# Attention's score products over 128 rows instead of 65

## The diff under test

`pass1` and `scores` read all 128 rows of their tiles instead of 65. The memset of ones in the key tile covers rows 64 to 127, and that of zeros in the query tile as well; row 64 of the query tile is then overwritten by the maxima as before. Rows 65 to 127 add zero times one to every product.

```diff
@@ pass1 (TensorE)
-                      AB.q65[b][hh][0:65, qt * 128:(qt + 1) * 128],
-                      AB.k65[b][hh][0:65, kq * 512:(kq + 1) * 512],
+                      AB.q65[b][hh][:, qt * 128:(qt + 1) * 128],
+                      AB.k65[b][hh][:, kq * 512:(kq + 1) * 512],
@@ scores (TensorE)
-                              AB.k65[b][hh][0:65, kt * 128:(kt + 1) * 128],
-                              AB.q65[b][hh][0:65, qb * 512:(qb + 1) * 512],
+                              AB.k65[b][hh][:, kt * 128:(kt + 1) * 128],
+                              AB.q65[b][hh][:, qb * 512:(qb + 1) * 512],
@@ attn_dve, ahead of the loop
-                dve.memset(AB.k65[b][hh][64:65, :], 1.0
+                dve.memset(AB.k65[b][hh][64:128, :], 1.0
@@ shift_rows (GpSimd)
-                pool.memset(AB.q65[t % 3][hh][64:65, :], 0.0
+                pool.memset(AB.q65[t % 3][hh][64:128, :], 0.0
```

## The program it belongs to

```python
x = x + 0.5 * _L0_ffn_ref(_layernorm(x), ...)
x = x + _L0_attn_ref(_layernorm(x), W_qkv, W_o, b_o)     # the change is here
x = x + 0.5 * _L0_ffn_ref(_layernorm(x), ...)
x = x + 0.5 * _L1_ffn_ref(...); x = x + _L1_attn_ref(...); x = x + 0.5 * _L1_ffn_ref(...)

def _L0_attn_ref(x, W_qkv, W_o, b_o):
    q, k, v = jnp.split(x @ W_qkv.T, 3, axis=-1)          # then split in 16 heads
    scores = jnp.einsum('bhqd,bhkd->bhqk', q, k) * scale
    weights = jax.nn.softmax(scores, axis=-1)
    out = jnp.einsum('bhqk,bhkd->bhqd', weights, v)
    return out.reshape(B, C, E) @ W_o.T + b_o
```

## Baseline

| | before |
|---|---|
| time, median of 3 runs (lowest to highest) | 3235.37 us (3235.2 to 3241.37) |
| profiled execution: its own time / span of its slowest core | 3242.79 us / 3241.3 us |
| spans of the 8 cores | 3202.4 to 3241.3 us |
| TensorE products busy | 2685.5 us, 83% |
| VectorE busy | 2003.6 us, 62% |
| ScalarE busy | 1669.8 us, 52% |
| mean granted TensorE clock of the 8 cores | 0.898 to 0.910 |
| attention's `pass1` products, first to last start | 924.5 to 1862.3 us |
| attention's `scores` products, first to last start | 1027.1 to 1944.3 us |

### One profiled run, no edit

One profiled execution on the slowest core, in us unless ns is written; L12 is line 12 of the kernel. 1 busy time (PEld: TensorE's weight loads), 2 busy tenths in 40 slices (PEclk: granted clock), 3 DMA queues, 4 the chain that ended last, 5 costly groups with the idle time before them and its releaser, 6 DMA issues.

```text
span 3241.3 us, 40411 instructions; the slowest of 8 cores (3202.4 to 3241.3 us)
## 1 busy us (share of the span) xinstructions
PE 2685.5 (83%) x11618; PEld 1144.4 (35%) x11618; DVE 2003.6 (62%) x2809; ACT 1669.8 (52%) x2015; POOL 415.8 (13%) x434
## 2 busy tenths in 40 slices
PE   1554758889379999999999987569889899989999
PEld 0221323334134434443343323234334344344443
DVE  3485948783567777777775505688697613543444
ACT  3875856562413666666664483357565524324331
POOL 0000011203310001100000010000201231421211
PEclk9876979999789989999895599789999999999999
DMA  7452463424611011101010044212424590300011
GB/s 244 137 161 88 132 198 90 117 63 136 162 20 20 16 22 30 31 11 30 24 24 4 7 118 119 92 50 72 134 66 124 116 248 4 53 1 1 1 43 62
DMA packets 150002, 248.70 MB, mean 77 GB/s; under 512 B 35296, under 2 KB 71456, under 8 KB 149792
## 3 DMA queue, kind: packets, MB, share of 16 engines
q1 hardware_dynamic: 110304, 189.27, 19.4%
q0 software_dynamic: 39488, 56.84, 8.2%
HBM read 210.16 MB, written 42.11 MB: 78 GB/s over the span
## 4 chain that ended last, share of the span: by engine, by line
PE 56%; DVE 17%; issue 11%; ACT 9%; DMA 6%; POOL 1%; DVEq 0%; SPq 0%; ACTq 0%; POOLq 0%
PE aups L1908 8%; PE fb L970 7%; PE apps L1961 7%; PE asps L1947 7%; PE fb L2578 6%; PE fb L905 4%; PE ajps L1880 3%; DVE fbig L1149 3%; DVE facc L1166 2%; DVE fy L1239 2%; DVE amx L2062 2%; PE fb L2709 2%; ACT fbig L1438 2%; PE asps L1928 2%; PE fb L2561 2%
## 5 line engine op out<-in xcount | busy, mean ns | idle before, releaser
L2062 DVE TENSOR_REDUCE amx<-aups 128x1 f32<-128x512 f32 x1024 | 663.0, 686 | 272.4 <-PE aups L1908 270.2
L2205 ACT ACTIVATE aet<-asps 128x1024 bf16<-128x1024 f32 x512 | 521.1, 1023 | 314.4 <-PE asps L1947 311.1
L905 PE MATMUL fb<-fxsc,fw1r 128*128 128x512 bf16 x2048 | 517.2, 399 | 99.0 <-DVE fbig L1154 51.8
L970 PE MATMUL fb<-fbig 128*128 128x512 bf16 x2048 | 507.4, 396 | 73.3 <-DVE fbig L1137 44.2
L1908 PE MATMUL aups<-ahd 65*128 65x512 bf16 x1024 | 383.9, 420 | 25.2 <-DMA ahd<-aqkb 11.3
L1961 PE MATMUL apps<-aet,avt 128*65 128x512 bf16 x1024 | 345.9, 422 | 19.9 <-ACT aet L2205 14.1
L1947 PE MATMUL asps<-ahd 65*128 65x512 bf16 x1024 | 343.6, 421 | 0.1
L905 PEld LDWEIGHTS fb<-fxsc,fw1r 128*128 128x128 fp8e4 x2048 | 201.6, 101 | 359.9 <-issue 158.1
L970 PEld LDWEIGHTS fb<-fbig 128*128 128x128 fp8e4 x2048 | 203.9, 101 | 340.1 <-issue 123.8
L1149 DVE SCALAR_TENSOR_TENSOR fbig<-fb,cw2sb,fbig 128x511 f32<-128x511 f32 x256 | 190.6, 744 | 81.4 <-ACT fbig L1438 80.4
L1438 ACT ACTIVATE fbig<-fb,cbsb,cw2sb 128x512 f32<-128x512 f32 x256 | 192.0, 767 | 56.2 <-PE fb L905 56.0
(11 more groups left out here) (257 smaller groups left out, 3010.6 us busy)
## 6 DMA issues: line engine op xcount, KB each, us to landing
fw1r<-wq SPq DMA_DIRECT2D x224, 128.0 KB, 2.1
fbig<-wq SPq DMA_DIRECT2D x112, 256.0 KB, 3.2
fw2f<-w2h SPq DMA_DIRECT2D x32, 512.0 KB, 4.0
fw2f<-w2h SPq DMA_DIRECT2D x64, 256.0 KB, 3.1
fbig<-w1h SPq DMA_DIRECT2D x31, 512.0 KB, 13.3
fxq<-x SPq DMA_DIRECT2D x8, 1024.0 KB, 9.7
fbig<-x POOLq DMA_DIRECT2D x32, 256.0 KB, 5.3
xa<-fbig POOLq DMA_DIRECT2D x32, 256.0 KB, 3.7
```

The costliest lines, as they stand in the source:

```text
L905: m = pe.matmul(out[:, :], sl[:, dc * 128:(dc + 1) * 128], xr[:, dc * 512:(dc + 1) * 512], start=(dc == 0), stop=(dc == DC - 1))
L970: m = pe.matmul(f_acc(p, half, j)[:, :], FB.w2r[n % 4][:, o + j * 128:o + (j + 1) * 128], FB.xi2[:, hc * 512:(hc + 1) * 512], start=(hc == ...
L2062: dve.tensor_reduce(AB.mx[t % 2][:, c:c + 1], AB.ups[hh][:, :], axis=AX.X, op=ALU.max).then_inc(S.p1_v, 1)
L2205: act.activation(AB.et[g % 3][:, :], AB.sps[g % 2][:, :], AF.Exp, scale=0.125).then_inc(S.ex_a, 1)
```

## A guess before measuring

TensorE's granted clock was taken as the bound. Savings of 72 us in the pair before the last and about 18 us from shorter dips gave 3235 - 90 = 3145 us, 8 times in 10 between 3115 and 3195 us.

## Timing with the edit

Change in run time: -2.6%.

The kernel takes 3154.49 us (median) where the one before takes 3236.78 us beside it: 82.3 us less, ratio 0.9741 with a 95% interval of 0.9722 to 0.976. Forecast were 3145 us and a range of 3115 to 3195 us. In the profiled executions the eight cores end at 3130.0 to 3153.0 us, and the mean granted clock of each, given as a part of full speed, is now 0.930 to 0.937 instead of 0.898 to 0.910. All ratios compare executions in the faster of two states: in some executions, with either kernel (one of the four after, 3431.73 us), the cores of one die stood at a lower granted clock (there 0.807 to 0.812), and these are left out.

The account below looks back on a forecast made before the run.

Parts of the forecast that it names:

- the clock was the limit, and rows the cause: TensorE's granted clock bounds attention and returns where more of the stream reads 128 rows; if rows do not matter, 3235 us.
- the clock does not follow the busy share alone: In the pair before the last, the clock stays at 0.50 for about 160 us although TensorE is always busy.
- wider products cost nothing: Score products' length goes by their 512 columns, so 128 rows add nothing; filling memsets take 1.8 us each, early.
- the clock would come back soon after each pause: At changes of pair, with both score products reading 128 rows, the clock was expected to recover soon after TensorE's pause.
- The short dips at earlier changes: Shorter clock dips at five or six other changes of pair: some 3 us each, about 18 us saved.
- the pair would end on VectorE's row maxima, at 88 us: Pair before the last: products need 86 us, VectorE's 128 maxima 88 us, so it ends near 88 us, 72 us saved.
- A lower clock for all cores: Case of wider products lowering every core's clock; its size is not in the text given; slower overall had chance 0.05.

## Afterwards

### Why the prediction was right, and where it missed

The main cause is TensorE's granted clock in attention. Attention multiplies queries by keys twice, in `pass1` for the row maxima and in `scores` for the softmax. It works on pairs of heads and weaves in the projections of later pairs; when the last pair but one is worked on, no projections are left. Before the change the clock fell to 0.50 at the start of this pair and stayed there, with TensorE busy all the time; the pair took 164.6 us. With 128-row score products the clock is 1.00 throughout and the pair takes 100.6 us. These 64.0 us, found alike on all eight cores (164.6 to 165.1 us before, 100.6 to 100.7 us after), are most of the 82.3 us.

**That the clock was the limit, and rows the cause: right, and shown.** The forecast took it from the pair with projections, where the clock came back after a pause, and from the pair without, where it did not. With only `pass1` widened, or only `scores`, the kernel was already faster (ratios 0.9751 and 0.9782, against 0.9741 for both). With 65-row score products and 64 unused 128-row products added to that pair, it was 1.6% faster; with the same 64 products over 65 rows it was 1.05% slower. Filling more columns of the array in the value product changed nothing (0.9993), and 96 rows in both score products did as much as 128 (0.9739). The pause at the start of the pair was the same before and after, 1.25 and 0.56 us without a product on core 4. One end is open: in the run with the wider value product one core of eight came back to 1.00 with 65-row score products, so few rows do not always hold the clock down.

**That the clock does not follow the busy share alone: right.** In the kernel before, TensorE of core 4 was busy for 20.00 of 20.00 us at 0.50 in each of the seven windows from 1720 to 1860 us; in the three windows from 1640 to 1700 us, at 1.00, it was busy for 17.78 to 19.84 us.

**That wider products cost nothing: right.** The median of a `pass1` product is 378 ns with 65 rows and 379 ns with 128; the memset on GpSimd took 1.80 us for one row and for 64. The weight loads of `pass1` have medians of 96 ns with 65 rows and 97 ns with 128. That a product's length goes by its columns, as the forecast had it, shows in the trace before in products of line 2655, all over 128 rows: 379 ns with 512 columns, 326 with 384, 273 with 256 and 219 with 128 (means, core 4).

**That the clock would come back soon after each pause: half right.** In most pauses it does not fall at all: from 1020 us to the end of that pair, 20 us windows show it below 1.00 on core 4 once (0.91) and on core 0 never. At the change into the last pair but one TensorE was busy for 7.54 of 10 us and the clock stood at 1.00 on core 4. The short dips at earlier changes had been put at five or six of 3 us each, 18 us in sum. The rows that were quoted for one of them show more: 10 us at 0.67 and 10 us at 0.65 lack 6.8 us of full clock. Before the change a core had two to five such dips, and without them the stretch ahead of the last pair but one became 28.3 us shorter on core 4 and 5.6 us on core 0.

**That the pair would end on VectorE's row maxima, at 88 us: the term that was mis-sized.** The forecast took 86 us of products on TensorE (about 389; the windows add up to 387) and 88 us of maxima on VectorE, and let the longer one alone set the end, for a saving of 72 us. It took 100.6 us, a saving of 64.0 us, because neither engine is full. In the chain of waits of core 4 after the change, steps look like this (start, us, what; L1908 is `pass1`, L1961 the value product and L1947 `scores`):

```profile
1701.60 0.22 PE aups L1908
1701.82 0.13 issue
1701.95 0.38 PE aups L1908
1702.33 0.43 PE apps L1961 x2
1702.76 0.43 PE asps L1947 x2
1703.19 0.55 PE aups L1908 x2
1703.74 0.43 PE apps L1961 x2
1704.17 0.43 PE asps L1947 x2
1704.60 0.22 PE aups L1908
1704.82 0.13 issue
```

The pattern returns after 3.00 us for two steps, so 64 steps need 96 us. Six products at 0.22 us would be 1.3 us a step; `pass1` has two buffers, shared between TensorE writing and VectorE reading, and where the next product waits for the maximum of its buffer, its own full 0.38 us and an "issue" gap of 0.13 us come on top. In the 20 us windows of that pair VectorE is busy for 16.6 to 17.7 us and TensorE for 17.5 to 19.1 us. The rest of the 100.6 us holds single longer waits for a maximum (1.09 and 0.54 us) and the gaps at the start of the pair; it was not added up further.

**A lower clock for all cores** did not come with the wider products: in the profiled execution the 20 us windows of core 4 from 940 to 1860 us stand at 1.00, but for one at 0.91, and the mean clock rose on all eight cores.

So the forecast 3145 us came 9 us short of 3154.49 us, and that it came so near is in part luck. The saving was put at 90 us and measured at 82.3 us. The pair gave 8.0 us less than forecast; the dips, put too small, gave 10.3 us more on core 4, which was the slowest core of the profile before, and 12.4 us less on core 0. The slowest core sets the time, and it need not be the same one in every run: in the two profiled executions the longest spans differ by 88.3 us (3241.3 and 3153.0), the medians by 82.3 us.

### What to carry to other kernels

Where TensorE is busy all the time, count its products in a window beside the granted clock: here 48 of 512 columns in 20 us at 0.50 (20.00 us busy) stood against 76 to 80 at 1.00 (17.5 to 19.1 us busy), a loss that the busy share hides. Where products of few rows make up the stream, padding the contraction with zeros is worth a try: here it held the clock at 1.00 where it had stood at 0.50, and cost no TensorE time (378 and 379 ns a product). Compare first a stretch that has full-height products woven in with one that lacks them. When two engines hand buffers to each other, take the longer of their busy times only as a floor: here 88 us of maxima stood in a pair of 100.6 us.

### What the runs showed of the hardware that was not expected

Half clock behaves like a state: with the wider value product, one core of eight ran the same narrow products at 1.00 for the rest of the pair once it had come up (78 products in 20 us), while core 4 of the same run stayed at 0.50 with 47. Where the clock fell also differed between cores that run the same program: before the change, at two to five of the six earlier changes of pair.
